# Output product of an expert stage as pairs of 64-column tiles, and two weight additions in one instruction

## The chip, the core and the metric

The kernel runs on one core of one Trainium2 chip. The metric is the device time of one execution in microseconds, as the median of several runs. TensorE multiplies (its two records are PE for a product and PEld for a load of stationary weights), VectorE is DVE, ScalarE is ACT, GpSimd is POOL, and SP issues the transfers. TensorE writes to eight banks of PSUM, and the other engines carry the results from there to SBUF.

## The reference

A tower of three blocks over 16 images: a token embedding from short Fourier transforms, a block that trains a two-layer network on its own keys and reads it out with the updated weights, and an expert block with a residual. The change touches the last of these, cut here to what it computes:

```python
h = h + _L0_ffn_ref(_layernorm(h, axis=-1), route_id, Wi, bi, Wr, br, Ws, bs, Wo, bo)

def _L0_ffn_ref(x, route_id, Wi, bi, Wr, br, Ws, bs, Wo, bo):
    route = jnp.repeat(route_id, n_tok // route_id.shape[0])      # one expert per 256 tokens
    h = jax.nn.relu(flat @ Wi.T + bi)                             # 64 -> 128
    for l in range(2):
        shared = (einsum('nd,shd->snh', h, Ws[l]) + bs[l]).mean(axis=0)
        routed = sum over e of where(route == e, h @ Wr[l, e].T + br[l, e], 0)
        h = jax.nn.relu(shared + routed + h)                      # 128 -> 128
    return h @ Wo.T + bo                                          # 128 -> 64
```

All of it is float32.

## The kernel before

Every engine runs its own program, written out in its order; semaphores are the only ties between them. The first stages (up to about 300 us) are the embedding, the learning block and its read-out. In the learning block the gradient product (L532 and L534) multiplies 64 stationary columns by 65 moving ones, alternately into the upper and the lower 64 partitions of one bank.

The expert stage works on 16 images, 1024 tokens each, in a loop `route_experts(i)`, i from 2 to 19, that TensorE, ScalarE and VectorE each have in their program. In step i, with n = i - 2, TensorE does, in this order:

- the input product of image n (L705): six products of 512 columns with 64 rows each, split in a high and a low part;
- in the even steps 4 to 14, and in step 3, eight transposes (`turn`, L654) for the pair of images that follows;
- the output product of image n - 2 (`output`, L685): eight `mm`, each with a stationary tile of 128 tokens of `hidF` and the 64 columns of `wot` moving, into one bank (`E_O[par]`);
- the two expert layers of image n (`layer`, L669): four groups of 256 columns each. The first waits for the activations of the input product (ScalarE L909, VectorE L1206) and for the weights, the second for ScalarE's L924.

Steps 18 and 19 hold an output product alone. In VectorE's program a step goes: L1206; in odd steps the sum of squares of the next pair (L1162, behind ScalarE's L874), in even ones L1154 and L1179; the residual add of the output product (L1228); in odd steps the reciprocal of the root (L1167, behind ScalarE's L880, which stands between the second and third L924) and the scaling L1172; and the last activations (L1242). L1172 feeds the next step's transposes.

GpSimd adds the weights: for each image and each of its four groups, `weights(n, g)` reads the expert's number (L1331) and adds the shared layer's weights, 128 columns and a column of biases, to the expert's, one instruction for each of the two layers (L1333), into `wuse`, which holds two images. Weights of image n wait until the activations of image n - 2 are done with theirs. After each second image L1378 adds the output bias to the residual rows, 1024 columns.

SP stores each half of a pair of images when L1228 has added it.

Of the kernel before, what the change touches and what calls it, by code (L numbers as in the profile page):

```python
# [25 lines left out]
ALU = mybir.AluOpType  # L26
# [3 lines left out]
B, C, T, V = 16, 64, 128, 64  # L30
D = 64
PATCH, STRIDE = 16, 8
NP = T // STRIDE
NJ = NP // 2
# [3 lines left out]
HID, EXPERTS, LAYERS = 128, 16, 2  # L38
GROUPS = 4
# [16 lines left out]
AT = {}  # L56
# [65 lines left out]
def tower(nc, x_even, x_odd, tokw, pack, experts, route, out):  # L122
    ctx = ExitStack()
    with ctx:
        def sb(name, shape, dt=F32):
            return ctx.enter_context(nc.sbuf_tensor(name, shape, dt))
# [10 lines left out]
        W = sb("W", [128, PACKED])  # L137
        w = {n: W[:, a:b] for n, (a, b) in AT.items()}
# [28 lines left out]
        def scratch(*shape):  # L167
            n = int(np.prod(shape))
            a = arena[:, at[0]:at[0] + n]
            at[0] += n  # L170
            if len(shape) == 2:
                return a.rearrange("p (a b) -> p a b", b=shape[1])
            if len(shape) == 3:
                return a.rearrange("p (a b c) -> p a b c", b=shape[1], c=shape[2])
            return a
# [20 lines left out]
        hidF = scratch(2, NP, 2 * V)  # L196
# [3 lines left out]
        wuse = scratch(LAYERS, 2 * GROUPS, WE)  # L200
# [4 lines left out]
        wr = hT[:, 0:LAYERS * layer_w].rearrange("p (l e n) -> p l e n", l=LAYERS, n=WE)  # L205
# [60 lines left out]
        E_H, E_X, E_O = (bank[0], bank[1], bank[2], bank[4]), (bank[7], bank[3]), bank[5:7]  # L266
# [118 lines left out]
        def _(pe):  # L385
            mm, tr = nc.tensor.matmul, nc.tensor.transpose
# [19 lines left out]
            for n in range(FOLDS):  # L406
                last = mm(F_W[n // 3][:, n % 3 * FOLD_W:(n % 3 + 1) * FOLD_W], tokw_sb[:, 128 * n:128 * n + 128],
                          tokw_sb[:, table_at:], start=True, stop=True)
# [265 lines left out]
            def output(n, part):  # L674
                par, p = n % 2, n // 2
                if part == 0:
                    if n == 0:
                        pe.wait_ge(h2t_out, B)
                    if par == 0:
                        pe.wait_ge(hF_act, 4 * (p + 1))  # L680
                        pe.wait_ge(hF_dve, 4 * (p + 1))
                    if n >= 2:
                        pe.wait_ge(out_added, n - 1)
                for m in range(part * NJ // 2, (part + 1) * NJ // 2):
                    last = mm(E_O[par][:, m * D:(m + 1) * D], hidF[:, p % 2, NJ * par + m], w["wot"],  # L685
                              start=True, stop=True)
                if part:
                    last.then_inc(wo_done, 1)

            def route_experts(i):  # L690
# [23 lines left out]
                if i >= 4:  # L714
                    output(i - 4, 0)
                    output(i - 4, 1)
# [535 lines left out]
        def _(pool):  # L1252
            tt, ts = nc.gpsimd.tensor_tensor, nc.gpsimd.tensor_scalar
# [10 lines left out]
            def weigh(i, k):  # L1264
                pool.wait_ge(normed, i + 1)
                if since(i, 1):
                    pool.wait_ge(logit_done, i)
                weights = w["wlr_row"].rearrange("p (a b d) -> p a b d", a=1, b=1).to_broadcast([128, 2, TILES, D])
                tt(by_halves(xlr), xh_of(k), weights, ALU.mult).then_inc(xlr_done, 1)  # L1269
# [54 lines left out]
            def retrieved(i):  # L1324
                pool.wait_ge(p1_done, i + 1)
                if i >= 2:
                    pool.wait_ge(h2_done, i - 1)
                tt(hs[:, i % 2], cols(hT, i), p1[:, i % 2], ALU.add).then_inc(hs_done, 1)  # L1328

            def weights(n, g, layers):  # L1330
                e = pool.value_load(route_ix[0:1, n * GROUPS + g:n * GROUPS + g + 1], min_val=0, max_val=EXPERTS)  # L1331
                for l in layers:
                    last = tt(wuse[:, l, n % 2 * GROUPS + g], wr[:, l, bass.ds(e, 1)].rearrange("p o n -> p (o n)"),  # L1333
                              w[("ws0", "ws1")[l]], ALU.add)
                return last

            square_sum, rate = stats[:, 1, 0], stats[:, 3, 0]
            half, t = newton[:, 0], newton[:, 1]
# [1 line left out]
            def root_guess():  # L1340
                pool.wait_ge(sq_summed2, 1)
                ts(t, square_sum, D * LN_EPS, None, ALU.add).then_inc(newton_step, 1)
                pool.wait_ge(newton_step, 1)
                ts(rate.bitcast(I32), t.bitcast(I32), -0.5, float(0x5F3759DF), ALU.mult, ALU.add
                   ).then_inc(newton_step, 1)
                ts(half, t, -0.5, None, ALU.mult).then_inc(newton_step, 1)

            def root_step(n, done):
                pool.wait_ge(newton_step, 4 * n + 3)
                tt(t, rate, rate, ALU.mult).then_inc(newton_step, 1)  # L1350
                pool.wait_ge(newton_step, 4 * n + 4)
                tt(t, t, half, ALU.mult).then_inc(newton_step, 1)
                pool.wait_ge(newton_step, 4 * n + 5)
                ts(t, t, 1.5, None, ALU.add).then_inc(newton_step, 1)
                pool.wait_ge(newton_step, 4 * n + 6)
                tt(rate, rate, t, ALU.mult).then_inc(done, 1)

            for i in range(B):
                retrieved(i)
                if i == 0:  # L1360
                    for name in ("ws0", "ws1"):
                        tt(w[name][:, 0:HID], w[name][:, 0:HID], w["ident"], ALU.add)
                if i == 7:
                    root_guess()
                if 7 <= i <= 9:
                    root_step(i - 7, newton_step if i < 9 else rate2_done)
                if i == 11:
                    pool.wait_ge(route_step, 6)
                    pool.wait_ge(wr_in[0], 16)
                    pool.wait_ge(wr_in[1], 16)  # L1370
                if 11 <= i <= 14:
                    last = weights(0, i - 11, range(LAYERS))
            last.then_inc(wuse_ready, 1)

            def bias_pair(p):
                pool.wait_ge(centred2, p + 1)
                pair = cols(resid, p, NP * D).rearrange("p (n d) -> p n d", d=D)
                tt(pair, pair, across(w["bo"], NP), ALU.add).then_inc(biased, 1)  # L1378

            for n in range(1, B):  # L1380
                if n >= 2:
                    pool.wait_ge(l2_done, 2 * n - 2)
                    pool.wait_ge(hF_act, 2 * n - 2)
                    pool.wait_ge(hF_dve, 2 * n - 2)
                for g in range(GROUPS):
                    last = weights(n, g, range(LAYERS))
                last.then_inc(wuse_ready, 1)
                if n % 2 == 1:
                    bias_pair(n // 2)
# [72 lines left out]
```

## Time and profile before

| | us |
|---|---|
| median of 3 runs | 425.86 (425.57 to 427.55) |
| the profiled execution | 422.62 |
| its span | 420.8 |
| PE busy in it | 385.5 |
| DVE busy | 321.2 |
| POOL busy | 260.6 |
| ACT busy | 221.0 |
| output product (L685), products | 31.1, in 256 records |
| weight additions (L1333) | 60.9, in 128 instructions |

A busy time is the time in which an engine had something in work; products on TensorE overlap each other, and the time from the start of one to the start of the next tells more than its duration. A float32 `mm` leaves two loads and two products in the trace, a transpose one of each. The chain that ended last is followed back from the last instruction, at each step to what released it or to the instruction before it.

### The profile page before, as it was taken

How to read it: one execution, taken by the hardware profiler on the slowest of the kernel's cores; microseconds unless marked ns; L12 is line 12 of the kernel's file. 1: busy time of each engine (PE TensorE's matmuls, PEld its weight loads, DVE VectorE, ACT ScalarE, POOL GpSimd, SP SyncE). 2: the span in 40 equal slices, each digit the busy share in tenths (PEclk: the TensorE clock that was granted, in tenths of full speed). 3: DMA queues.
4: the chain of work that ended last, by engine and by line, in shares of the span. 5: the costliest groups of instructions: out<-in, count | busy, mean ns of one | idle time of the engine just before them, and what ended most of it. 6: DMA issues, size and time to landing. Idle time of an engine off the chain costs nothing.

```text
span 420.8 us, 9225 instructions
## 1 busy us (share of the span) xinstructions
PE 385.5 (92%) x3209; PEld 254.4 (60%) x3209; DVE 321.2 (76%) x432; ACT 221.0 (53%) x427; POOL 260.6 (62%) x262
## 2 busy tenths in 40 slices
PE   7898999998996789999999889989969999999995
PEld 6555555555554346666666564434548878887884
DVE  2269999999999389999999953678697877777342
ACT  2142242242343587887787504667756565656532
POOL 1989889899895325434543604477886658576640
PEclk9999999999999599999999999999989999999999
DMA  7878678678660000000000000302000010110102
GB/s 298 329 260 335 267 263 317 234 281 318 221 286 2 1 0 4 2 2 2 2 2 2 2 2 0 107 13 98 2 0 25 28 51 26 51 51 28 51 26 76
DMA packets 7674, 42.70 MB, mean 101 GB/s; under 512 B 850, under 2 KB 978, under 8 KB 3282
## 3 DMA queue, kind: packets, MB, share of 16 engines
q1 hardware_dynamic: 7634, 42.16, 26.3%
q8 instruction: 26, 0.43, 0.4%
q14 instruction: 14, 0.11, 0.1%
HBM read 37.97 MB, written 4.19 MB: 100 GB/s over the span
## 4 chain that ended last, share of the span: by engine, by line
PE 57%; issue 12%; DVE 11%; POOL 11%; DMA 4%; ACT 3%; DVEq 1%; SPq 0%; POOLq 0%; ACTq 0%
PE bank L669 13%; PE bank L392 11%; PE bank L685 7%; POOL arena L1284 7%; DMA arena<-x_odd 4%; PE bank L548 4%; POOL arena L1269 4%; PE bank L705 3%; PE bank L532 3%; PE bank L569 3%; PE bank L634 3%; DVE arena L997 3%; PE bank L542 2%; PE bank L654 2%; PE bank L565 2%
## 5 line engine op out<-in xcount | busy, mean ns | idle before, releaser
L419 PE MATMUL bank<-arena,patch_w 128*64 128x256 f32 x832 | 97.3, 383 | 4.0 <-POOL arena L1284 2.3
L1284 POOL TENSOR_TENSOR arena<-arena 128x1024 f32<-128x1024 f32 x32 | 91.2, 2872 | 12.8 <-DMA arena<-x_odd 11.2
L1333 POOL TENSOR_TENSOR arena<-hT,W 128x129 f32<-128x129 f32 x128 | 60.9, 507 | 32.0 <-DVE arena L1242 30.4
L419 PEld LDWEIGHTS bank<-arena,patch_w 128*64 128x64 f32 x832 | 56.8, 137 | 36.0 <-issue 4.7
L669 PE MATMUL bank<-arena 128*128 128x256 f32 x256 | 61.2, 393 | 3.6 <-issue 3.5
L1311 POOL TENSOR_TENSOR arena<-arena 128x512 f32<-128x512 f32 x16 | 20.4, 1275 | 56.2 <-ACT arena L833 56.2
L669 PEld LDWEIGHTS bank<-arena 128*128 128x128 f32 x256 | 46.4, 194 | 13.2 <-issue 4.0
L392 PE MATMUL bank<-xT,W 64*64 64x256 f32 x384 | 50.7, 402 | 0.2
L749 ACT ACTIVATE rows<-arena 128x512 f32 (+1 forms) x16 | 10.1, 631 | 66.4 <-DVE arena L997 66.4
L924 ACT ACTIVATE arena<-bank,arena 128x256 f32<-128x256 f32 x64 | 26.5, 471 | 27.5 <-PE bank L669 27.4
L1328 POOL TENSOR_TENSOR arena<-hT,arena 128x512 f32<-128x512 f32 x16 | 21.5, 1344 | 29.1 <-ACT arena L861 29.0
L1031 DVE TENSOR_TENSOR arena<-arena 128x1024 f32<-128x1024 f32 x16 | 32.9, 2055 | 8.5 <-DMA arena<-x_odd 8.5
L685 PEld LDWEIGHTS bank<-W,arena 128*128 128x128 f32 x256 | 29.7, 192 | 4.7 <-issue 3.2
L685 PE MATMUL bank<-W,arena 128*128 128x64 f32 x256 | 31.1, 275 | 1.3 <-issue 1.3
L1242 DVE TENSOR_SCALAR arena<-bank,arena 128x256 f32<-128x256 f32 x32 | 14.0, 479 | 21.1 <-PE bank L669 20.6
L997 DVE TENSOR_TENSOR arena<-arena,stats 128x512 f32<-128x512 f32 x16 | 29.7, 1854 | 0.6
L1269 POOL TENSOR_TENSOR arena<-arena,W 128x512 f32<-128x512 f32 x16 | 20.4, 1276 | 14.2 <-DVE arena L997 14.2
L392 PEld LDWEIGHTS bank<-xT,W 64*64 64x64 f32 x384 | 21.7, 136 | 6.8 <-issue 1.7
L392 PE MATMUL bank<-xT,z_w 64*64 64x256 f32 x128 | 22.6, 433 | 2.1 <-ACT z_w L803 2.1
L1319 POOL TENSOR_TENSOR arena<-rows,alr 128x520 f32 (+1 forms) x16 | 24.1, 1506 | 0.0
L1131 DVE TENSOR_TENSOR arena<-bank,arena 128x512 f32<-128x512 f32 x16 | 10.9, 688 | 15.4 <-ACT arena L855 15.4
L548 PE MATMUL bank<-arena,W 128*128 128x512 f32 x32 | 18.0, 646 | 4.0 <-DVE arena L1052 4.0
(145 smaller groups left out, 797.7 us busy)
## 6 DMA issues: line engine op xcount, KB each, us to landing
arena<-x_even SPq DMA_DIRECT2D x16, 1056.0 KB, 4.9
arena<-x_odd SPq DMA_DIRECT2D x16, 1024.0 KB, 7.4
out<-arena SPq DMA_DIRECT2D x16, 256.0 KB, 2.0
hT<-experts SPq DMA_DIRECT2D x2, 1096.5 KB, 5.3
W<-pack SPq DMA_DIRECT2D x1, 931.0 KB, 9.2
hT<-tokw SPq DMA_DIRECT2D x1, 576.0 KB, 3.6
W<-pack SPq DMA_DIRECT2D x1, 96.0 KB, 9.2
route_sb<-route SPq DMA_DIRECT2D x1, 0.2 KB
```

Source lines behind the costliest of these rows:

```text
L392: last = mm(out[D * r:D * r + D, h * COLS // 2:(h + 1) * COLS // 2], weight[part], xT[part, bass.ds(i * COLS + r * (COLS // 2), COLS // 2) ...
L419: last = mm(out[D * h:D * h + D], patch_w[:, t, part], blocks[:, h * NJ // 2:(h + 1) * NJ // 2], start=start, stop=stop, skip_group_check= ...
L548: mm(A_Z1[:, :], w["w1_bd"], y1k[:, k], start=True, stop=True).then_inc(z1_done, 1)
L669: last = mm(E_H[out_at + g // 2][:, (g % 2) * GC:(g % 2 + 1) * GC], wuse[:, l, n % 2 * GROUPS + g, 0:HID], hid[:, g * GC:(g + 1) * GC], st ...
L685: last = mm(E_O[par][:, m * D:(m + 1) * D], hidF[:, p % 2, NJ * par + m], w["wot"], start=True, stop=True)
L924: f(hid1[:, g * GC:(g + 1) * GC], E_H[second + g // 2][:, (g % 2) * GC:(g % 2 + 1) * GC], ACT.Relu, bias=wuse[:, 0, par * GROUPS + g, HID: ...
L997: tt(xh_of(k), by_halves(cen[:, k]), rates, ALU.mult).then_inc(normed, 1)
L1031: tt(diffs(t), shifts(k, t), twice(k, t), ALU.subtract).then_inc(diff_done[t], 1)
L1269: tt(by_halves(xlr), xh_of(k), weights, ALU.mult).then_inc(xlr_done, 1)
L1284: tt(diffs(t), shifts(k, t), twice(k, t), ALU.subtract).then_inc(diff_done[t], 1)
L1319: tt(x_rows[:, other], rows[:, bass.ds((i - 1) * 2 * TILES, 2 * TILES), :], rate, ALU.mult).then_inc(x_scaled, 1)
L1333: last = tt(wuse[:, l, n % 2 * GROUPS + g], wr[:, l, bass.ds(e, 1)].rearrange("p o n -> p (o n)"), w[("ws0", "ws1")[l]], ALU.add)
```

## The change

Two edits. In `output` each `mm` of 128 stationary columns becomes two of 64, whose results go to the upper and lower 64 partitions of the same bank: the array is used as two halves of 128 rows by 64 columns. In `weights` one instruction adds both layers, with a first dimension of two in all three operands, where a loop had one for each layer.

```diff
                 for m in range(part * NJ // 2, (part + 1) * NJ // 2):
-                    last = mm(E_O[par][:, m * D:(m + 1) * D], hidF[:, p % 2, NJ * par + m], w["wot"],
-                              start=True, stop=True)
+                    for h in range(2):
+                        last = mm(E_O[par][V * h:V * h + V, m * D:(m + 1) * D],
+                                  hidF[:, p % 2, NJ * par + m, V * h:V * h + V], w["wot"],
+                                  start=True, stop=True, skip_group_check=True)
                 if part:
                     last.then_inc(wo_done, 1)
...
-            def weights(n, g, layers):
+            def weights(n, g):
                 e = pool.value_load(route_ix[0:1, n * GROUPS + g:n * GROUPS + g + 1], min_val=0, max_val=EXPERTS)
-                for l in layers:
-                    last = tt(wuse[:, l, n % 2 * GROUPS + g], wr[:, l, bass.ds(e, 1)].rearrange("p o n -> p (o n)"),
-                              w[("ws0", "ws1")[l]], ALU.add)
-                return last
+                both = W[:, AT["ws0"][0]:AT["ws1"][1]].rearrange("p (l n) -> p l n", l=LAYERS)
+                return tt(wuse[:, :, n % 2 * GROUPS + g], wr[:, :, bass.ds(e, 1)].rearrange("p l o n -> p l (o n)"),
+                          both, ALU.add)
...
-                    last = weights(0, i - 11, range(LAYERS))
+                    last = weights(0, i - 11)
...
-                    last = weights(n, g, range(LAYERS))
+                    last = weights(n, g)
```

On TensorE, in an even step and the odd one behind it, before (the transposes, the output product, the layers, the input product; the names are banks and tensors, the figures rows by columns of the moving operand's product, and in the last place the count):

```order
L654 MATMUL bank<-W,arena 128x128 x8
L685 MATMUL bank<-W,arena 128x64 x8
L669 MATMUL bank<-arena 128x256 x8
L705 MATMUL bank<-x_hi,wi_w 128x512 x2
L705 MATMUL bank<-x_lo,wi_w 128x512 x2
L705 MATMUL bank<-x_hi,wi_w 128x512 x2
L685 MATMUL bank<-W,arena 128x64 x8
L669 MATMUL bank<-arena 128x256 x8
```

The same place after:

```order
L654 MATMUL bank<-W,arena 128x128 x8
L686 MATMUL bank<-W,arena 64x64 x16
L669 MATMUL bank<-arena 128x256 x8
L707 MATMUL bank<-x_hi,wi_w 128x512 x2
L707 MATMUL bank<-x_lo,wi_w 128x512 x2
L707 MATMUL bank<-x_hi,wi_w 128x512 x2
L686 MATMUL bank<-W,arena 64x64 x16
L669 MATMUL bank<-arena 128x256 x8
```

Nothing changed its place; eight products became sixteen of half the height between the same neighbours.

On GpSimd, the bias addition of a pair and the weights of one group behind it, before:

```order
L1378 TENSOR_TENSOR rows<-rows,W 128x1024
L1331 TENSOR_LOAD route_ix
L1331 ISA x2
L1333 ISA
L1333 TENSOR_TENSOR arena<-hT,W 128x129
L1333 ISA
L1333 TENSOR_TENSOR arena<-hT,W 128x129
```

And after:

```order
L1379 TENSOR_TENSOR rows<-rows,W 128x1024
L1333 TENSOR_LOAD route_ix
L1333 ISA x2
L1335 ISA
L1335 TENSOR_TENSOR arena<-hT,W 128x2x129
```

Of a group's two additions, with a step of address arithmetic ahead of each, one of twice the size is left.

## Rows read from the trace of the kernel before

**Rows 1.** The page, part 4: the chain that ended last, by engine.
```profile
PE 57%; issue 12%; DVE 11%; POOL 11%; DMA 4%; ACT 3%; DVEq 1%; SPq 0%; POOLq 0%; ACTq 0%
```

**Rows 2.** That chain in order of time, 370 to 390: start, us, what.
```profile
374.35 1.73 PE bank L685 x16
376.08 3.54 PE bank L669 x16
379.62 0.91 PE bank L705 x6
380.53 1.93 PE bank L685 x16
```

**Rows 3.** Timeline of TensorE, a step B, then A: start, us, what, count.
```profile
374.08 1.86 PEld L685 LDWEIGHTS bank<-W,arena 128*128 128x128 f32 x16
...
374.19 1.90 PE L685 MATMUL bank<-W,arena 128*128 128x64 f32 x16
375.92 0.43 PE L669 MATMUL bank<-arena 128*128 128x256 f32 x1
...
380.46 2.00 PE L685 MATMUL bank<-W,arena 128*128 128x64 f32 x16
382.30 0.65 PE L669 MATMUL bank<-arena 128*128 128x256 f32 x2
```

**Rows 4.** Timeline of TensorE in the learning stage: one gradient product and what follows.
```profile
232.70 0.27 PE L532 MATMUL bank<-arena 128*64 128x65 f32 x1
...
233.63 0.22 PE L532 MATMUL bank<-arena 128*64 128x65 f32 x1
233.64 0.22 PE L534 MATMUL bank<-arena 128*64 128x65 f32 x1
233.79 0.66 PE L542 MATMUL bank<-W,arena 128*128 128x128 f32 x4
```

**Rows 5.** Two stretches: engines' busy time, granted clock (PEclk), share of DMA, GB/s.
```profile
191.00:245.00 54.00, 52.08 (x621) 33.81 (x618) 49.41 (x72) 37.93 (x65) 23.73 (x18) 1.00 0.01 2
319.00:412.00 93.00, 92.83 (x572) 75.19 (x571) 61.31 (x90) 54.66 (x119) 60.58 (x111) 1.00 0.11 41
```

**Rows 6.** Timeline of VectorE and ScalarE in the same step A.
```profile
380.60 0.75 DVE L1206 TENSOR_SCALAR arena<-bank,W 128x512 f32<-128x512 f32 x1
382.23 1.22 DVE L1162 TENSOR_REDUCE stats<-arena 128x16 f32<-128x1024 f32 x1 [0.88 <-ACT arena L874]
383.36 0.68 DVE L1228 TENSOR_TENSOR arena<-bank,rows 128x512 f32<-128x512 f32 x1
...
384.20 0.30 ACT L880 ACTIVATE stats<-stats,eps 128x16 f32<-128x16 f32 x1
...
384.83 1.23 DVE L1172 TENSOR_TENSOR arena<-arena,stats 128x1024 f32<-128x1024 f32 x1
386.17 0.88 DVE L1242 TENSOR_SCALAR arena<-bank,arena 128x256 f32<-128x256 f32 x2
```

**Rows 7.** GpSimd's groups by form (count, busy, mean ns), then its timeline.
```profile
L1333 POOL TENSOR_TENSOR arena<-hT,W 128x129 f32<-128x129 f32 x128 | 60.9, 507 | 32.0 <-DVE arena L1242 30.4 <-issue 1.6
...
L1311 POOL TENSOR_TENSOR arena<-arena 128x512 f32<-128x512 f32 x16 | 20.4, 1275 | 56.2 <-ACT arena L833 56.2
...
L1297 POOL TENSOR_TENSOR wi_w<-W,wi_w 128x256 fp32r<-128x256 f32 x1 | 0.6, 636 | 0.1
...
381.42 3.37 POOL L1333 TENSOR_TENSOR arena<-hT,W 128x129 f32<-128x129 f32 x8 [1.07 <-DVE arena L1242]
```

**Rows 8.** Timeline at the stage's start; last row, the same VectorE line later.
```profile
307.67 1.99 POOL L1378 TENSOR_TENSOR rows<-rows,W 128x1024 f32<-128x1024 f32 x1
...
308.06 2.68 DVE L1154 SCALAR_TENSOR_TENSOR arena<-stats,rows 128x1024 f32<-128x1024 f32 x1
...
311.61 0.63 PE L669 MATMUL bank<-arena 128*128 128x256 f32 x1 [3.48 <-issue]
...
374.05 1.22 DVE L1154 SCALAR_TENSOR_TENSOR arena<-stats,rows 128x1024 f32<-128x1024 f32 x1
```

**Rows 9.** The chain in order of time, the end of the span.
```profile
413.69 3.77 PE bank L685 x32
```

## The prediction

> **What bounds the kernel now.** Read the page first: the chain that ended last lies on TensorE for 57% of the span [rows 1]. A share over the whole span is a mean over stages, so the next view is the chain in order of time inside the expert stage. There it is TensorE alone, piece after piece without a gap [rows 2]: the input product, sometimes eight transposes, the output product (L685), the two layers (L669). What L685 takes is therefore paid in full, as long as nothing else becomes late when it gets shorter. The granted clock is 1.00 in this stage, the 2.4 GHz level, and the same in the earlier stage that I borrow a price from [rows 5].
>
> The output product runs 16 times, eight `mm` each. Every float32 `mm` leaves two records (a load of weights and a product, twice), so a product is 16 records, x256 in all. In steps without transposes, call them A, the first L685 starts at 380.46 and the first L669 at 382.30: 1.84 us. In steps with transposes, B, it is 374.19 to 375.92: 1.73 us [rows 3]. That is 0.112 us from record to record. A moving operand of 64 columns is half of L534's job below, so the array cannot be what takes 0.112: the load of 128 stationary columns does. In L669, with 256 moving columns, 16 records take 3.54 [rows 2], 0.221 each: there the same load hides under the columns.
>
> **The TensorE edit.** Each `mm` becomes two, with 64 stationary columns each, on the two column halves: 32 records for 16. Does a pair run side by side, and does the shorter load hide? The trace has the same form elsewhere. The gradient product of the learning stage (L532 and L534) is 128 rows by 64 columns, 65 moving columns, alternately on the two halves, 16 pairs of records in a row. The two of a pair start 0.01 us apart; the first pair starts at 232.70, the last at 233.63 [rows 4]. With the first step's load of about 0.11 taken off, that is 0.058 a pair, where a record with 128 stationary columns takes 0.112 now.
>
> The price that comes with it is a change of the array's shape. Behind L534 the next full-width instruction starts 0.15 after the last pair (233.64 to 233.79) [rows 4], and its first load is no longer hidden, which I put at half a 128-column load, 0.05. So from first output record to first L669 record it is 233.79 - 232.70 = 1.09, plus 0.05.
> - A: 1.84 - 1.14 = 0.70 saved. The step before (64 rows by 128 columns) forces a change already, so none is added on entry. There are 8: the odd steps 5 to 17, and step 16, which has no transposes left to do.
> - B: transposes have the shape 128 by 128, as L685 had, so a change is added on entry. Today the load starts at 374.08 and the first product at 374.19 [rows 3]; with a change, load and product start together about 0.15 behind the last transpose (374.08), at 374.23. That is 0.04 more: 1.73 - 1.14 - 0.04 = 0.55. There are 6, the even steps 4 to 14.
> - The last two products stand alone at the end, 3.77 us as one piece of the chain [rows 9]. 32 pairs take 0.94 + 16 x 0.058 + 0.22 for the end of the last = 2.1: 1.7 saved. The add behind it (L1228) and the store follow as before.
>
> Sum: 8 x 0.70 + 6 x 0.55 + 1.7 = 10.6 us.
>
> **Who is late next.** In A the first L669 must wait for the hidden activations: VectorE's L1206 runs 380.60 to 381.35 [rows 6]. The earlier start of L669 is 380.46 + 1.09 = 381.55: after it, by 0.2, the release included 0.1 or so. That is the tightest place and I book nothing for it; if it is late, it is late by about 0.1 in each of 8 steps. VectorE's later work in A hangs on L1162 at 382.23, which follows ScalarE's squares and doesn't move. Behind it stand L1228 (0.68, from 383.36), the reciprocal and L1172 (1.23). Today L1172 waits for L880, which waits its turn behind two L924, which wait for the layers; these move forward. It can then run from about 384.3 instead of 384.83, and end at about 385.55, where L1242 is wanted at 386.17 - 0.70 = 385.47. So VectorE gives back under 0.1 there, and it has the slacker step B to recover in. ScalarE's L880 (384.20) would move to 383.50, and L1162 ends at 383.45: free by 0.05. Everything in A fits, with nothing to spare.
>
> **The GpSimd edit.** Two adds of 129 columns become one of 258. An add of 129 takes 0.51 in the mean (0.42 back to back: 3.37 for 8), one of 256 columns with two inputs took 0.64, one of 512 took 1.28 [rows 7]. These are the ends; I take 0.70, near the 256. Per step that is 4 x 0.7 = 2.8 against 3.4, and GpSimd stands idle 1.07 before its adds in a step A [rows 7], so in the steady state it is worth nothing: TensorE needs these weights a layer later.
>
> At the start of the stage it can matter. The first steps show VectorE's L1154 at 2.68 us, where GpSimd's L1378 ran for 1.99 from 307.67; TensorE then stood idle for 3.48 until 311.61 [rows 8]. L1154 takes 1.22 elsewhere, so the two do not run side by side: one waits for the other. One long add holds VectorE off for longer at a time than two short ones (up to 0.7 for 0.4), but the block of adds, and L1378 behind it, end sooner. I count zero, with 1.0 lost and 0.5 gained as bounds.
>
> **Against the median.** The profiled execution took 422.62, with a span of 420.8; the median of the timed runs is 425.86, 3.24 more, and no view says where. I take the saving over unchanged: 425.86 - 10.6 = **415.2**. With 8 x 0.2 lost in A, 1.0 at the start and 0.8 of measurement it is 418.6; with 0.5 gained at the start and the changes of shape half hidden (14 x 0.07 = 1.0) it is 413.7, and 413.4 with a little measurement.
>
> **Rivals.**
> 1. The pairs run as borrowed, but the other engines don't follow. A has no slack; if L1206, L1162 and L880 each come 0.1 to 0.15 late, A saves 0.3 only, and the start loses 1.0: 425.86 - 10.6 + 8 x 0.4 + 1.0 = 419.4. For it: VectorE's chain in A above. Against: B has idle time in it, and chains of a tenth each are needed. Chance 0.12, from 418.6 to 423.
> 2. Slower: the loads of a pair do not hide. Place: between the pairs of L686. If the two 64-column loads go one after the other (half of 0.112 each) and the product (0.054) follows, a pair costs 0.166. Over 15 steps that is 0.81 more than now, plus 0.05 for the added changes: 8 x 0.86 + 6 x 0.90 + 1.7 = 14 us, 440. With the two loads side by side but not under a product it is 0.110 a pair, and only the changes of shape are left: about 0.9 more, 426.8. It turns from gain to loss at 0.108 a pair. Rows 4 speak against both, with 0.058 on the same shape at the same clock. Chance 0.04 for the first and 0.03 for the second.
> The Trainium skill has a rule for this (TensorE: Matmul & The Clock Gate, section on the mechanism of row and column tiling): a load of weights overlaps matmuls in flight only where the row group differs. Both halves here use all rows, so by that rule this rival would hold and the time would be 426.8 at best; the trace disagrees, by the 0.058 a pair of rows 4.
> 3. GpSimd becomes the bound: if the merged add costs what 512 columns cost, 1.28, then a step takes it 4 x 1.28 + 1.0 (half of L1378) + 0.8 before its first add = 6.9, against the 6.8 of a step now, and nothing is gained: about 426. It begins to bind at 1.05 an add. Against: 256 columns took 0.64. Chance 0.02.
>
> **How the numbers follow.** Forecast, 413.4 to 418.6: 0.76. Rival 1: 0.12. Rival 2: 0.07. Rival 3: 0.02. Below 413.4: 0.03. The range 413.4 to 419.6 adds half of rival 1 to the forecast: 0.82. By the bound of 0.5% (2.1 us, about what a measurement of this kernel tells from none): faster 0.91, same 0.05 (the second half of rival 2, and rival 3), slower 0.04 (the first half of rival 2).
>
> **What would show it.** L686 in 16 pairs of starts, 0.01 apart within and 0.058 between: right; 0.11 or more between pairs: rival 2. The first layer record 1.1 after the first output record in A, and the layers without a new gap before them: the 0.70. A gap there that VectorE's L1206 ends, or a wait of the second layer for ScalarE behind L880: rival 1. The merged add at 0.6 to 0.8 and GpSimd still idle before its block: rival 3 wrong. The end piece at 2.1 instead of 3.77. The first layer of the second step near 311.6: the start neutral. The forecast is wrong in its ground if the chain of the expert stage no longer lies on TensorE.

## The result, and the profile after

The changed kernel took 413.22 us (median of four runs, 411.75 to 415.17) against 425.72 for the kernel before beside it (four runs, 425.08 to 427.55): a ratio of 0.9709, with a 95% interval of 0.9661 to 0.9758. The forecast was 415.2, with 413.4 as its lower end. The change gave more than forecast, and the median lies 0.2 under the range. In the profiled executions the time went from 422.62 to 411.75, which is 10.87; the sum had been 10.6.

The page after begins with the span, and in part 1 the busy time of each engine with its share and its instructions:

```profile
span 410.0 us, 9609 instructions
...
PE 375.8 (92%) x3465; PEld 243.0 (59%) x3465; DVE 321.0 (78%) x432; ACT 221.3 (54%) x427; POOL 250.8 (61%) x198
...
PE 55%; issue 12%; DVE 12%; POOL 11%; ACT 4%; DMA 4%; DVEq 1%; SPq 0%; POOLq 0%; ACTq 0%
...
L1335 POOL TENSOR_TENSOR arena<-hT,W 128x258 f32<-128x258 f32 x64 | 50.2, 803 | 32.3 <-DVE arena L1244 31.5
```

The third line is part 4, the chain by engine: it stays with TensorE, 57% [rows 1] becoming 55%. The fourth is the merged addition: 64 of 803 ns in the mean, where there were 128 of 507 [rows 7]. All line numbers behind the edit are two or so higher: L685 is L686, L705 is L707, L1206 is L1208, L1154 is L1156.

The chain of the expert stage in order of time (start, us, what), a step A, then a step B, and the end:

```profile
323.97 0.91 PE bank L707 x4
324.88 1.08 PE bank L686 x32
325.97 3.74 PE bank L669 x16
329.71 0.91 PE bank L707 x6
330.62 1.02 PE bank L654 x8
331.64 1.08 PE bank L686 x32
332.73 3.68 PE bank L669 x16
...
404.46 2.10 PE bank L686 x64
```

This answers to [rows 2, 9]. The output product is 1.08 of the chain in both kinds of step, where it was 1.93 and 1.73. The two layers became longer by 0.14 in each: 3.74 and 3.68, where before they were 3.60 and 3.54. That is the price of the change of shape. A step A saves 0.85 - 0.14 = 0.71, a step B 0.65 - 0.14 = 0.51, and the end piece 3.77 - 2.10 = 1.67.

TensorE in a step A, as a timeline (start, us, engine, what, count), first cut off at 362.6, then whole:

```profile
362.10 0.69 PE L686 MATMUL bank<-W,arena 128*64 128x64 f32 x16
```

```profile
362.10 1.15 PE L686 MATMUL bank<-W,arena 128*64 128x64 f32 x32
363.20 3.79 PE L669 MATMUL bank<-arena 128*128 128x256 f32 x16
```

Sixteen further records, which are eight pairs, take 1.15 - 0.69 = 0.46: 0.058 a pair, as on the borrowed rows [rows 4]. The two records of a pair start 0.006 apart. From the first output record to the first layer record it is 363.20 - 362.10 = 1.10; [rows 3] had 1.84.

The other engines in the same step, where [rows 6, 7] showed them before:

```profile
362.24 0.75 DVE L1208 TENSOR_SCALAR arena<-bank,W 128x512 f32<-128x512 f32 x1
...
365.87 1.22 DVE L1174 TENSOR_TENSOR arena<-arena,stats 128x1024 f32<-128x1024 f32 x1
367.10 0.88 DVE L1244 TENSOR_SCALAR arena<-bank,arena 128x256 f32<-128x256 f32 x2
```

```profile
363.08 2.65 POOL L1335 TENSOR_TENSOR arena<-hT,W 128x258 f32<-128x258 f32 x4 [1.09 <-DVE arena L1244]
```

L1208 ends at 362.99, 0.2 ahead of the first layer record. L1174 ends just as L1244 begins, without a gap. GpSimd still stands idle for 1.09 before its block (the bracket), where it was 1.07. From the second step to the last layer the chain shows no piece of VectorE, ScalarE or GpSimd between those of TensorE, only 0.17 of "issue" (time in which TensorE waits for nothing that the profile shows) at 392.70, which stood there before, too (at 400.55).

At the stage's start three rows answer to [rows 8]:

```profile
307.13 2.00 POOL L1379 TENSOR_TENSOR rows<-rows,W 128x1024 f32<-128x1024 f32 x1
...
308.50 1.72 DVE L1156 SCALAR_TENSOR_TENSOR arena<-stats,rows 128x1024 f32<-128x1024 f32 x1
...
311.09 2.47 PE L669 MATMUL bank<-arena 128*128 128x256 f32 x5 [2.53 <-issue]
```

The merged additions let GpSimd reach L1379 earlier, at 307.13 where it was 307.67. VectorE's L1156 lies beside it for a shorter time, 1.72 instead of 2.68 [rows 8]. The layers of the second step start at 311.09 instead of 311.61, though the read-out ahead of the stage ended 0.18 later (its last product, L634, starts at 300.06 instead of 299.88). So the start gained 0.5 to 0.7. That is a difference of two effects, as the chain of before and then of after shows:

```profile
305.33 0.90 DVE arena L1138
...
308.65 2.96 issue
```

```profile
305.45 1.23 DVE arena L1140
...
309.11 1.99 issue
```

VectorE's L1140 (L1138 before) takes 0.33 longer, since a merged addition lies beside it, and the wait in which L1156 falls is 0.97 shorter.

### The profile page after: what moved, and what is told of

The parts are those of the page before. It is cut to its first block, busy times and chain, and to the rows that moved or that the text cites. A ratio compares the mean times of both kernels' runs of the same rounds, so it can differ in the third digit from the quotient of the medians.

```text
span 410.0 us, 9609 instructions
## 1 busy us (share of the span) xinstructions
PE 375.8 (92%) x3465; PEld 243.0 (59%) x3465; DVE 321.0 (78%) x432; ACT 221.3 (54%) x427; POOL 250.8 (61%) x198
## 4 chain that ended last, share of the span: by engine, by line
PE 55%; issue 12%; DVE 12%; POOL 11%; ACT 4%; DMA 4%; DVEq 1%; SPq 0%; POOLq 0%; ACTq 0%
PE bank L669 14%; PE bank L392 11%; POOL arena L1286 7%; PE bank L686 4%; DMA arena<-x_odd 4%; PE bank L548 4%; POOL arena L1271 4%; PE bank L707 3%; PE bank L532 3%; PE bank L569 3%; PE bank L634 3%; DVE arena L999 3%; PE bank L542 2%; PE bank L654 2%; PE bank L565 2%
## 5 line engine op out<-in xcount | busy, mean ns | idle before, releaser
L1286 POOL TENSOR_TENSOR arena<-arena 128x1024 f32<-128x1024 f32 x32 | 91.3, 2872 | 13.1 <-DMA arena<-x_odd 11.5
L1335 POOL TENSOR_TENSOR arena<-hT,W 128x258 f32<-128x258 f32 x64 | 50.2, 803 | 32.3 <-DVE arena L1244 31.5
L926 ACT ACTIVATE arena<-bank,arena 128x256 f32<-128x256 f32 x64 | 26.5, 472 | 19.1 <-PE bank L669 19.1
L1244 DVE TENSOR_SCALAR arena<-bank,arena 128x256 f32<-128x256 f32 x32 | 14.0, 480 | 17.8 <-PE bank L669 17.8
L1133 DVE TENSOR_TENSOR arena<-bank,arena 128x512 f32<-128x512 f32 x16 | 10.9, 688 | 15.1 <-ACT arena L857 15.1
L532 PEld LDWEIGHTS bank<-arena 128*64 128x64 f32 x256 | 16.1, 137 | 7.1 <-issue 6.7
L392 PE MATMUL bank<-xT,r_w 64*64 64x256 f32 x128 | 19.5, 402 | 0.9
```

Of the source, the lines that this page charges most:

```text
L392: last = mm(out[D * r:D * r + D, h * COLS // 2:(h + 1) * COLS // 2], weight[part], xT[part, bass.ds(i * COLS + r * (COLS // 2), COLS // 2) ...
L532: mm(A_G[0:64, 0:XW], dz0_rows[:, other, t], x_rows[:, other, t], start=first, stop=final, skip_group_check=True)
L926: f(hid1[:, g * GC:(g + 1) * GC], E_H[second + g // 2][:, (g % 2) * GC:(g % 2 + 1) * GC], ACT.Relu, bias=wuse[:, 0, par * GROUPS + g, HID: ...
L1286: tt(diffs(t), shifts(k, t), twice(k, t), ALU.subtract).then_inc(diff_done[t], 1)
L1335: return tt(wuse[:, :, n % 2 * GROUPS + g], wr[:, :, bass.ds(e, 1)].rearrange("p l o n -> p l (o n)"), both, ALU.add)
```

## The experiments

One length recurs below, "the stage": from the start of the last read-out product (L634) to the end of the span. It leaves out what an execution loses earlier. Before it is 120.95, after 109.89, so the change took 11.06 out of it. A second measure is the mean granted clock of an execution, which is known for every run of the sets in this section.

**The change again, and its two parts apart.** The changed kernel once more, with more runs; the pairs alone, with two additions kept:

```diff
-                both = W[...]
-                return tt(wuse[:, :, ...], wr[:, :, ...], both, ALU.add)
+                for l in layers:
+                    last = tt(wuse[:, l, ...], wr[:, l, ...], w[("ws0", "ws1")[l]], ALU.add)
+                return last
```

and the merged addition alone, with `output` left as it was before (against the kernel before):

```diff
-                for l in layers:
-                    last = tt(wuse[:, l, ...], wr[:, l, ...], w[("ws0", "ws1")[l]], ALU.add)
-                return last
+                both = W[...]
+                return tt(wuse[:, :, ...], wr[:, :, ...], both, ALU.add)
```

> The changed kernel once more, with more timed runs. Its profiled execution is 410.0 us long against 420.8, 10.8 less, which is the sum of the prediction (10.6); the medians differ by 12.5. Theory 1: the sum is the whole effect, and the other 1.7 us is scatter between executions, which lies ahead of the expert stage and has nothing to do with the change. Then over more rounds the saving comes out near 10.8 us, a ratio of about 0.9745 (0.973 to 0.976). Theory 2: the change saves 1.5 to 2 us more in ordinary executions than in the profiled one (the slow part of an execution of before is one that the change shortens). Then the ratio stays at 0.971 or below.

> The 64-column pairs alone; the weights are added by two instructions, as before. Theory 1: the pairs carry all but the start of the stage: eight steps A save 0.69 each, six steps B 0.50 each, the end 1.7, together 10.2 us, a ratio of 0.976; the first layer of the second step starts at about 311.6, as before, with L1154 at 2.7 us. Theory 2: the merged addition is worth the missing 1.5 to 2 us: then this kernel is at 0.9755 and the changed one at 0.971, a difference of more than 0.004.

> The merged addition alone; the output product is 128 columns wide, as before. Theory 1: it gives the 0.5 us at the start of the expert stage that the two traces show (the second step's first layer at 311.1 instead of 311.6, L1154 at 1.7 instead of 2.7) and nothing later, since GpSimd waits in every step: a ratio of 0.9988, hardly to be told from 1. Theory 2: 1.5 to 2 us, 0.996.

| | median us | ratio | 95% | stage |
|---|---|---|---|---|
| before, beside them | 423.68 (422.83 to 427.64) | | | 120.95 |
| the change again | 412.20 (412.00 to 414.02) | 0.9726 | 0.9690 to 0.9761 | 109.93 |
| pairs alone | 412.86 (412.23 to 414.47) | 0.9734 | 0.9698 to 0.9770 | 110.60 |
| merged addition alone | 423.65 (422.30 to 426.00) | 0.9992 | 0.9966 to 1.0018 | 120.50 |

The pairs take 10.35 out of the stage, the merged addition 0.45, and both 11.0. The ratio 0.9726 lies between what the two theories wanted (0.9745 and 0.971), and the 0.45 lies below what the medians can tell. Where it comes from shows in the chain at the stage's start. First the pairs alone, then the merged addition alone:

```profile
313.77 5.38 PE bank L669 x16
```

```profile
311.49 5.38 PE bank L669 x16
```

Counted from their own last read-out products, which start at 302.05 and 300.31, this is 11.72 and 11.18. Before it was 11.73, after 11.03. The 0.15 between the last two is no effect of the pairs: it also lies between two traces of the changed kernel (11.03 and, in its last runs below, 11.17). So the whole of the merged addition's gain lies at the start, at the bound that the prediction gave it. Its loss there shows with it alone, too: L1140 takes 1.22 in both traces with merged additions and 0.90 and 0.89 in both with two. With two additions L1156 takes 2.67 there, as before; with one it takes 1.71. In each trace that is what is left of the bias addition when it starts, and 1.08 or 1.09: after, L1379 ends at 309.13, which is 0.63 into L1156's 1.72; before, L1378 ended at 309.66, 1.60 into 2.68. The weight additions that follow it here add nothing. So L1156 is held by the bias addition, and the merged additions let that one end sooner.

**Where the 0.14 of the shape lies.** The output product before the transposes in a step B, so that it follows the input product (64 rows by 128 columns) and one change of shape falls away:

```diff
-                if i == 3 or (i % 2 == 0 and i >= 4 and real(i)):
-                    for q in range(2):
-                        turn(i // 2, q)
                 if i >= 4:
                     output(i - 4, 0)
                     output(i - 4, 1)
+                if i == 3 or (i % 2 == 0 and i >= 4 and real(i)):
+                    for q in range(2):
+                        turn(i // 2, q)
```

> The changed kernel with the output product ahead of the transposes in the six steps B instead of behind them. In the changed kernel's step B the array changes shape three times: input product (64 by 128) to transposes (128 by 128), to output product (128 by 64), to layers (128 by 128). In this order the transposes and the layers stand next to each other and there are two changes. If a change of shape costs what the trace shows (first output record 0.20 behind the last transpose instead of 0.11, first layer record 0.15 behind the last pair and the load of 0.11 in the open), each B saves about 0.25, six of them 1.5 us, a ratio of about 0.970 where the changed kernel has 0.9745. If the gap in step B is not the change of shape but time that issue takes at any border, this kernel is equal to the changed one within 0.3 us.

It took 412.71 (411.66 to 414.28), a ratio of 0.9737 (0.9702 to 0.9773), and its stage 109.98, against 109.93 for the change beside it: nothing. Its chain in a step B:

```profile
341.81 0.92 PE bank L707 x4
342.73 0.17 issue
342.90 1.15 PE bank L686 x32
344.05 1.02 PE bank L654 x8
345.08 3.48 PE bank L669 x16
```

The layers behind the transposes fall from 3.68 to 3.48, so a change of shape does cost 0.2. But the output product needs VectorE's last activations of the step before. In this kernel these end at 342.80 (341.92 and 0.88), and TensorE waits 0.17 for them, with 0.07 more for the first record. The transposes had covered that wait. The gain was there and was paid out again at the next wait.

**Is it the two halves or the smaller load?** The halves in runs: four tiles on the upper half, four on the lower, and again, instead of in turn:

```diff
-                for m in range(part * NJ // 2, (part + 1) * NJ // 2):
-                    for h in range(2):
+                for h in range(2):
+                    for m in range(part * NJ // 2, (part + 1) * NJ // 2):
```

> The changed kernel with the two halves of the output product one after the other instead of in turn: four tiles on the upper half, then four on the lower, twice. The number of instructions, their shapes and the changes of shape stay the same; only that neighbours now lie on the same half is new. If a pair is fast because its two halves run side by side, this takes as long as 32 records in a row on one half: at the 0.058 that a pair takes now, 1.86 us instead of 0.93, all of the saving in the steps gone (the span near 421 to 422). If it is the shorter load alone that makes the product fast, and the halves don't matter, it stays near 0.93 to 1.1 and the span near 410 to 412.

One execution took 417.57, with a stage of 115.97: about half of the gain. The chain in a step B, then in a step A:

```profile
371.82 1.47 PE bank L686 x32
373.29 3.68 PE bank L669 x16
...
377.87 1.47 PE bank L686 x32
379.34 3.74 PE bank L669 x16
```

Neither expectation held, and the starts of the records say why. Within one half they are 0.058 apart, where the second rival of the prediction put load and product one after the other at 0.110, so the load of 64 columns hides even under a product on the same half. With no overlap 32 of them would take 32 x 0.058 = 1.86. But the second half's first record starts at 372.034, 0.29 behind the first half's first at 371.746, while the first half still starts records until 372.203. Of eight records in a run the last three start after the next run's first one. So the smaller load halves the time from record to record (0.112 to 0.058), but there are twice as many records: alone it gains nothing. The whole gain is the two halves at work at once, and TensorE reaches it partly even where the program doesn't alternate.

**Does L1156 wait for L1379 at the start?** The first pair's bias addition moved to GpSimd's read-out loop:

```diff
+                if i == 10:
+                    bias_pair(0)
...
-                if n % 2 == 1:
+                if n % 2 == 1 and n >= 3:
                     bias_pair(n // 2)
```

> The changed kernel with GpSimd's bias addition for the first pair (2.0 us, L1379) moved from behind the weights of the second image into the read-out loop, step 10, where GpSimd has room. In the changed kernel VectorE's L1156 takes 1.72 us at the start of the expert stage, in the kernel before 2.68, and 1.22 elsewhere; theory: it waits for GpSimd's long addition. Then it comes down to 1.22, or up to 1.9 if it meets the next weights, the second step's first layer starts 0.3 to 0.6 us earlier, and the time from the last L634 to the end falls from 109.9 to 109.3 to 109.6; a ratio about 0.001 lower. If L1156 is long for another reason, nothing changes there.

It took 413.64 (412.51 to 414.74), a ratio of 0.9739 (0.9703 to 0.9776). VectorE at the stage's start, and then in the read-out, beside GpSimd's moved addition:

```profile
310.64 1.21 DVE L1156 SCALAR_TENSOR_TENSOR arena<-stats,rows 128x1024 f32<-128x1024 f32 x1
```

```profile
290.46 1.89 DVE L1140 TENSOR_TENSOR arena<-arena 128x512 f32<-128x512 f32 x1
292.27 2.29 DVE L1156 SCALAR_TENSOR_TENSOR arena<-stats,rows 128x1024 f32<-128x1024 f32 x1
```

```profile
288.81 2.99 POOL L1362 TENSOR_TENSOR rows<-rows,W 128x1024 f32<-128x1024 f32 x1
```

With the bias addition out of the way L1156 takes 1.21, and the stage 109.52, which is 0.4 shorter: it was L1379 that held it. But in the read-out the same addition (L1362) now lies beside L1140, and the additions of GpSimd behind it come later and lie beside L1156 and the next L1140. The two instructions shown take 1.27 and 1.66 at this place after the change, and the next L1140 1.76 instead of 0.68. From its first to its last product L634 takes 46.12 instead of 44.49, 1.6 more, so the kernel as a whole loses about 1.2 in this trace; the expected gain of 0.001 in the ratio did not come. The collision is moved, not removed. The Trainium skill says of this (GPSIMD Engine Reference, section 1, Specifications) that GpSimd shares its SBUF interfaces with VectorE and contends with instructions that have two SBUF inputs; the three lengths of L1156, 2.68, 1.72 and 1.21, agree.

**Where the executions differ.** What stood against the prediction was less the stage than the medians: 425.7 before in the first comparison, 423.7 to 424.5 beside the later kernels. The granted clock was the suspect. In windows (busy time, granted clock, share of DMA, GB/s), the kernel before, then after, then the pairs alone:

```profile
136.00:148.00 12.00, 8.35 (x44) 0.57 0.00 1
150.00:155.00 5.00, 4.87 (x40) 1.00 0.00 0
311.00:315.00 4.00, 3.39 (x8) 0.59 0.00 0
```

```profile
136.00:148.00 12.00, 8.04 (x46) 0.57 0.00 1
150.00:155.00 5.00, 5.00 (x40) 1.00 0.00 0
311.00:315.00 4.00, 3.91 (x11) 0.58 0.02 4
```

```profile
150.00:155.00 5.00, 4.80 (x20) 0.66 0.00 0
```

Before and after fall from the 2.4 to the 1.2 GHz level at the same two places. At the first, at the start of the learning stage, TensorE waits 2.14 for ScalarE, and five us later 2.07 for VectorE; ahead of the second lies the wait for the second step's first layer, 2.53 to 3.48. The profiled execution of the pairs alone fell once more, in 150 to 155, and reached the gradient product at 162.19 instead of 160.20. Its time was 414.45, where its others were 412.23 to 414.47.

So in the next kernel TensorE multiplies an identity by itself (fillers below: products that nobody reads), into a bank that is overwritten later, in three waits at the start of the learning stage. This adds work and leaves the outputs as they are:

```diff
+            def warm_passes(count):
+                for _ in range(count):
+                    mm(A_Y1T[:, 0:128], w["ident"], w["ident"], start=True, stop=True)
+            warm_passes(9)
             pe.wait_ge(setup_act, 1)
...
+                if i in (0, 1):
+                    warm_passes((9, 6)[i])
```

> The changed kernel with products that nobody reads (9, 9 and 6 of 128 by 128) put on TensorE at the start of the learning stage, at the three places where it waits. In all traces so far the granted clock falls to the 1.2 GHz level there, between 137 and 148 us; in the trace of tensor_only it fell a second time, between 150 and 155, and that execution reached the gradient product 1.7 us later than the others. Theory: the scatter between executions, and with it the 1.7 us by which the prediction was off, comes from there. Then, if these products hold the clock at 2.4 GHz, the learning stage starts 1.5 to 3 us earlier (the ratio falls from 0.9726 to 0.966 to 0.969) and the timed runs lie within 1 us of each other. If the scatter has another origin, they still spread over 2 to 3 us. If the products themselves delay the work that waits, it is slower by up to 1 us.

It took 411.27 (409.24 to 414.12), a ratio of 0.9700 (0.9654 to 0.9747). In its profiled execution the clock is 1.00 from 136 to 165. The runs still lie 5 us apart, but by their clock: means of 0.998 and 0.999 go with 409.60 and 409.24, 0.995 with 411.26 and 411.29, 0.987 and 0.986 with 413.74 and 414.12. The last two must have had falls that this kernel's fillers don't reach; they were not traced.

Then four places, in both kernels, with 4, 9, 10 and 10 fillers (the first ahead of the last features' turn), and the change beside them once more:

> The kernel before with products that nobody reads at four waits at the start of the learning stage (4, 9, 10 and 10 of 128 by 128), so that the granted clock stays up there. With warm_after it asks what the change is worth when both kernels run at the same clock. Theory 1: 10.6 to 11.0 us, the sum of the prediction, and the rest of the first result came from executions of before that ran at a lower mean clock than the profiled one. Then this kernel's best executions are near 420.5 at a clock of 0.99 and more, and its pairing with warm_after at equal clocks differs by 10.6 to 11.0. Theory 2: the change is worth 12 or more also at equal clocks.

> The changed kernel with the same filling products. Expected against keep_clock (three places, 411.3 in the median, 409.2 to 414.1): the fourth place closes the first gap in which the clock used to fall, so more of its executions should be at a clock above 0.99 and near 409.5; a ratio of 0.965 to 0.968. If the clock still falls in several executions, these products are not enough to decide it.

> The changed kernel once more, on the same chip as the three above, to compare them with it. Expected 411.7 to 414.0 in single executions, a ratio of 0.970 to 0.975.

And as a fourth kernel the changed one with these fillers, eight more in the wait of the second step's first layer, and VectorE's `sum_pair(3)` (L1149) behind the last activations instead of ahead of them. Against the changed kernel with fillers:

```diff
+                if i == 3:
+                    pe.wait_ge(hF_act, 2)
+                    for _ in range(8):
+                        mm(E_H[second][:, 0:128], w["ident"], w["ident"], start=True, stop=True)
...
-                if i == 3:
-                    sum_pair(3)
...
                     centre_pair(2)
+                if i == 3:
+                    sum_pair(3)
```

> warm_after, and two edits at the start of the expert stage. There the second step's first layer waits until 311.1 in the changed kernel, the granted clock falls to the 1.2 GHz level, and the two layers take 5.3 us instead of 3.7. Eight filling products go into that wait, and VectorE's sum of the fourth pair's rows (L1149, 1.2 us), which stands ahead of the sum of squares that ScalarE and the second layer wait for, goes behind the step's last activations. Expected: the two layers down to 3.7 to 4.2, 1.1 to 1.6 us less than warm_after, a ratio near 0.962. If the clock alone were lifted, the second layer would still wait for L1164; if the sum alone moved, the products would still run at half the clock.

| | median us | ratio | 95% |
|---|---|---|---|
| before, beside them | 424.21 (422.89 to 427.74) | | |
| before with fillers | 421.89 (420.75 to 426.27) | 0.9961 | 0.9925 to 0.9996 |
| the change again | 412.54 (411.42 to 414.49) | 0.9720 | 0.9676 to 0.9764 |
| the change with fillers | 410.04 (409.91 to 411.22) | 0.9653 | 0.9614 to 0.9693 |
| with eight more and L1149 later | 408.86 (408.39 to 408.98) | 0.9623 | 0.9584 to 0.9663 |

The last one beats both kernels, and its six runs lie within 0.6 us. Its windows, and its second step in the chain:

```profile
136.00:148.00 12.00, 11.94 (x105) 1.00 0.01 2
...
311.00:315.00 4.00, 3.99 (x23) 1.00 0.00 0
```

```profile
307.09 1.79 PE bank L732 x16
308.87 0.77 issue
309.64 2.86 PE bank L679 x12
312.50 0.01 issue
312.51 1.13 PE bank L679 x4
```

L732 are the eight fillers. The two layers (L679 here) take 2.86 + 1.13 = 3.99 where they took 5.31 at the lower level. But the clock is not what most of the 1.2 us comes from. The profiled execution of the change with fillers has none in this wait, and its clock is 1.00 from 311 to 315 as well. Its two layers still end 5.13 after they start, since the second one stands still for 1.14:

```profile
310.80 2.86 PE L679 MATMUL bank<-arena 128*128 128x256 f32 x12 [2.53 <-issue]
314.80 1.13 PE L679 MATMUL bank<-arena 128*128 128x256 f32 x4 [1.14 <-ACT arena L936]
```

ScalarE's L936 (L926 in the changed kernel) comes late there because its work on the sum of squares, ahead of it, does, and L1149 stands ahead of that sum on VectorE. The stage is 109.63 in this trace, 109.89 to 110.06 in three traces of the changed kernel, which have the low clock there, and 108.55 with L1149 later. So in the traces the low clock costs this place 0.3 to 0.4, and L1149's place 1.1. Moving L1149 at the low clock was not tried.

The same execution shows a fall that no filler reaches, in the read-out behind waits of 1.07 and 0.56:

```profile
275.00:279.00 4.00, 3.69 (x24) 0.57 0.00 0
```

From its first to its last product the read-out takes 45.97 instead of 44.49. This was the slowest of the six, 411.22, where the others took 409.91 to 410.34.

In the kernel before with fillers the time follows the clock too: 420.75 to 421.03 at 0.996, 421.14 to 421.47 at 0.993, 424.22 to 426.27 at 0.983 and 0.981. At 0.996 in both, the change is worth 420.94 - 410.34 = 10.6, from three executions and a single one.

## Why the prediction was right in direction and too small in size

**What held.** Every price on TensorE was right within a tenth:

| term | predicted us | measured us |
|---|---|---|
| a pair | 0.058 | 0.058 |
| step A, eight times | 0.70 | 0.68 to 0.71 |
| step B, six times | 0.55 | 0.51 |
| the end piece | 1.7 | 1.67 |
| the stage, pairs alone | 10.6 | 10.35 |

Step B is 0.04 under: the change of shape on entry took 0.20 from the last transpose to the first output record, which was 0.11 [rows 3] and had been put at 0.15.

Rival 1, engines that don't follow, did not occur. L1208 ended 0.2 ahead of the layers, and L1174 met L1244 without a gap; "nothing to spare" was right, and nothing was lost. Rival 2, loads that don't hide, fell with the 0.058. By the Trainium skill's rule (TensorE: Matmul & The Clock Gate, section The mechanism) a load overlaps matmuls in flight only where the row group differs; the section's opening also lets a load into the background weight buffer go ahead. The trace after disagrees with the "only": 0.058 for pairs that use the same rows, and in the runs of halves 0.058 between records on the same rows and the same columns. Rival 3, GpSimd as the bound, fell with 803 ns in the mean against the 1.05 us that it needed.

**What failed** is the step "Against the median": "I take the saving over unchanged". The two medians of the first comparison lie 12.5 apart, the profiled executions 10.9. Two terms make the difference from 10.6.

The smaller is the start of the stage. It was booked at nothing with 0.5 as its upper bound, and it gave that bound: 0.45 of the stage by the merged addition alone, and 0.55 to 0.70 at the start in the three traces with it that were counted above. Both reasons in the text came true (the block of additions and L1378 end sooner; one long addition holds VectorE off longer), but they are not equal: L1140 loses 0.33, and the wait with L1156 in it gives back 0.82 to 0.97, because L1378 holds that one for less long.

The larger one is the difference of 3.24 between the profiled execution and the median of before, of which the text says that "no view says where". The later runs show no constant of the kernel there, but falls of the clock that some executions have and others don't. In the three sets of runs beside the experiments, the kernel before took 422.83 to 424.21 in its 14 executions with a mean clock of 0.984 (median 423.1), and 426.88 to 427.74 in the four at 0.969. The profiled execution, 422.62 at 0.984, was one of the least disturbed. The changed kernel took 412.4 in the median of ten executions at 0.983. So at the same clock the change is worth 423.1 - 412.4 = 10.7. That the sum of 10.6 meets this is partly luck: the pairs gave 10.35, and the gain at the start, booked at nothing, fills the gap. The first comparison had four executions of before at 425.08 and more, as only 10 of the later 45 were, while two of the four of after (411.75 and 412.51) had the clock 0.983. The first medians lie 2.6 above 423.1 and 0.8 above 412.4, and 10.7 + 2.6 - 0.8 is the 12.5. Allowing 0.3 us on the fast side for a term of 3.24 that nothing explained, with a chance of 0.03 below it, was the error; the range should have held a share of it open in both directions.

**What stays open.** The clocks of the first four executions of before are not on record, so that they had extra falls is concluded from their times. Nor does any run show what makes a fall come in one execution and not in the next: the wait of 2.53 before the second step's first layer brought one in the trace after and none in that of the change with fillers. None of 16 executions of the changed kernel was below a mean of 0.979, while 15 of 45 of before were at 0.977 or lower; the change may make extra falls rarer, and its medians are 11.5 and 11.7 apart from those of before beside them rather than 10.7. Which fall it would spare was not traced. The clock's mean doesn't fix the time either: at 0.983 the changed kernel ran from 411.75 to 414.49.

## What to carry to other kernels

Price a form of instruction from rows of the same shape elsewhere in the trace, and book the change of shape on entry and exit separately: this gave every step within 0.05 us. Two small tiles are worth it when both halves of the array are at work; a smaller load alone gains nothing, since there are twice as many records. And before a saving is carried from one profiled execution to a median, compare that execution's granted clock and time with the others: an unexplained difference belongs in the range, in both directions, and fillers in a few long waits can remove part of it: in the changed kernel four places brought the spread of six runs from 3.1 to 1.3 us, in the kernel before the same four left it at 5.5. When a clock has been lifted, ask again what the stage waits for: here most of the last 1.2 us came from moving one instruction of VectorE.

## What the runs showed of the hardware

- Products on the two column halves overlap even if the program issues eight on one and then eight on the other: the second run's first record started 0.29 behind the first run's, 0.17 before the first run's last.
- A change of the array's shape took 0.15 to 0.18 from the last pair of halves to the first layer record and 0.20 from the last transpose to the first pair, where it was 0.11 at both places before, and with its first load in the open the whole came to 0.14 to 0.2 us of the chain.
- While GpSimd added 1024 columns with two inputs, VectorE's L1156 stood still: its 1.08 to 1.21 us came on top of what was left of that addition. A weight addition that is already running does this, too: in the read-out L1156 took 1.66 beside one of 258 columns and 1.43 beside two of 129, and L1140 at the stage's start 1.22 and 0.89. The one that starts later waits: at 343.62 in the kernel with the output product first an addition of 258 columns, which takes 0.64 alone, took 1.65 behind an L1156 of 1.22.
- At the 1.2 GHz level the two layers of the second step took 5.31 to 5.46 in the traces, at 2.4 GHz 5.13 with the wait for ScalarE in between, and 4.0 without it. In the last kernel 41 products that nobody reads, placed in five waits, and L1149 behind the last activations, took the median from 412.5 to 408.9 and the spread of six runs from 3.1 to 0.6 us.
